# Weighted sums divided on GpSimd for four jobs at a time, masks behind both score products, and a feed-forward without a loop

### What does this kernel compute?

```python
def attention(x):                 # x is layer-normed before
    q = (x @ wq)                  # 8 heads of 128, 2 key/value groups
    k = (x @ wk_down) @ wk_up     # latents of 32
    v = (x @ wv_down) @ wv_up
    scores = causal(q @ k.T * 128 ** -0.5)
    return (softmax(scores) @ v) @ wo
def ffn(x):                       # x is layer-normed before
    h = silu(x @ w1.T * s1) * (x @ w2.T * s2)
    h = gelu(h @ h1.T * sh1)
    h = gelu(h @ h2.T * sh2)
    return h @ w3.T * s3
x = x + layernorm(attention(layernorm(x)))
x = x + layernorm(ffn(layernorm(x)))
```

### What does the change do?

- At the end of a job VectorE takes the reciprocal straight from the turned sums, and sums the three parts into `y_lat`, undivided. GpSimd multiplies `y_lat` by the reciprocals, in one instruction for four jobs (512 elements per partition): of the first batch at step 23 of the head, of the second at step 3 of the next head. In the last head it does so job by job.
- The note of whether a low weight is other than zero becomes a maximum of absolute values, one column for each head (`w_cut`); one comparison is added in the last head.
- In a pair wider than 512, the products with the mask come behind both score products, not each behind its own.
- The four passes of the feed-forward's loop are written out. In each group, the projection of the next group's attention output (L200, 16 products) moves from between the second and the third of four slices of the gated layer to behind the fourth.

```diff
+WEIGH = 3
-        sums = sb("sums", [P, TPG, VW], F32)
-        rden = sb("rden", [P, TPG], F32)
+        rden = sb("rden", [P, BATCH * KT], F32)
...
+                def weigh(h, first, jobs):
+                    tiles = slice(first * TPG, (first + jobs) * TPG)
+                    pool.wait_ge(y_read, FREE_Y + h * JOBS + first + jobs)
+                    y = W["y"][:, tiles, ds(h * LAT, LAT)]
+                    pool.tensor_tensor(y, y, rden[:, tiles].unsqueeze(2).to_broadcast([P, jobs * TPG, LAT]), ALU.mult)\
+                        .then_inc(y_weighed, 1)
...
+                        if h and p == WEIGH:
+                            weigh(h - 1, QG, QG)
+                        if not last and p == STEPS // BATCH + WEIGH:
+                            weigh(h, 0, QG)
+                        if last and (job := ended(p - WEIGH)) is not None:
+                            weigh(h, job, 1)
+                        if last and p == STEPS - 1:
+                            weigh(h, JOBS - 1, 1)
...
                 def weigh_sum(job, h):
-                    dve.wait_ge(y_chain, FREE_SUMS + 2 * (h * JOBS + job))
+                    tiles = slice(job * TPG, (job + 1) * TPG)
                     dve.wait_ge(sums_ready, h * JOBS + job + 1)
-                    dve.tensor_reduce(sums[:, :, :], turned_sums[job % 2][:, :, 0:VC].rearrange("p t (n c) -> p t c n", n=VPARTS),
+                    if h:
+                        dve.wait_ge(y_weighed, BATCH * (h - 1) + job // QG + 1)
+                    dve.reciprocal(rden[:, tiles], turned_sums[job % 2][:, :, LAT])
+                    parts = turned_sums[job % 2][:, :, 0:VC].rearrange("p t (n c) -> p t c n", n=VPARTS)
+                    dve.tensor_reduce(W["y"][:, tiles, ds(h * LAT, LAT)], parts[:, :, 0:LAT, :],
                                       AX.X, ALU.add).then_inc(y_read, 1)
-                def weigh_denominator(job, h):
...
-                def weigh_divide(job, h):
...
-                            dve.scalar_tensor_tensor(out=W["w_cut"][:, :], in0=W["w_lo"][:, part].bitcast(F32),
-                                                     scalar=0.0, in1=W["w_cut"][:, :], op0=ALU.not_equal,
-                                                     op1=ALU.max).then_inc(cut_noted, 1)
+                            dve.tensor_reduce(W["w_cut"][:, h:h + 1], W["w_lo"][:, part].bitcast(F32), AX.X,
+                                              ALU.max, apply_absolute_value=True).then_inc(cut_noted, 1)
...
+                    apart = pair.width > GT
                     for kt, q0, at, diagonal in pair.tiles:
...
-                        if diagonal:
-                            last = pe.matmul(s_t[k % 2][:, at:at + P], W["identb"][:, :], mask_k[:, :],
-                                             start=False, stop=True)
+                        if diagonal and not apart:
+                            last = mask(at)
+                    for kt, q0, at, diagonal in pair.tiles:
+                        if diagonal and apart:
+                            last = mask(at)
...
         def groups(eng, body):
-            with eng.Fori(0, GROUPS // 2) as i:
+            for i in range(GROUPS // 2):
...
                         for m in range(MT):
-                            if m == 2:
-                                pe.wait_ge(nrm_ready, j + 1)
-                                F.project(pe, j + 1, psX)
                             if m >= 2:
                                 pe.wait_ge(prod_done, MT * j + m - 1)
                             for n, w in enumerate(("w1", "w2")):
                                 product(ring[2 * m % 4 + n][:, :], w, 0, m, xh[:, :], xl[:, :], True, True)\
                                     .then_inc(in_ready, 1)
+                        pe.wait_ge(nrm_ready, j + 1)
+                        F.project(pe, j + 1, psX)
```

More of the change, by code:

```diff
@@ L93, in layer @@
         W["w_lo"] = sb("ffn_w_lo", [P, FFN_COLS], F32R)
-        W["w_cut"] = sb("ffn_w_cut", [P, FFN_COLS // HEADS], BF16)
+        W["w_cut"] = sb("ffn_w_cut", [P, HEADS], F32)
         W["ones"] = sb("ones", [P, 1], F32)
@@ L400, in _ @@
                 pool.memset(W["ones"][:, :], 1.0)
-                pool.memset(W["w_cut"][:, :], 0.0)
                 pool.memset(zeros[:, :, :, :], 0.0)
@@ L700, in attend @@
         sums_ready = sem("sums_ready")
-        y_chain = sem("y_chain")
+        y_weighed = sem("y_weighed")
         y_read = sem("y_read")
-        y_done = sem("y_done")
-        FREE_MAX, FREE_ST, FREE_P, FREE_Y, FREE_SUMS = 2, 2, NP_BUF, 2, 1
+        FREE_MAX, FREE_ST, FREE_P, FREE_Y = 2, 2, NP_BUF, 2
         def turns(p, h, last):
@@ L764, in _ @@
                 for j in range(2):
-                    sp.wait_ge(y_chain, FREE_SUMS + 2 * ((HEADS - 1) * JOBS + j + 1))
+                    sp.wait_ge(y_weighed, BATCH * (HEADS - 1) + j + 1)
                     F.load_y(sp, j, j)
@@ L852, in _ @@
                 dve.sem_inc(y_read, FREE_Y)
-                dve.sem_inc(y_chain, FREE_SUMS)
                 def maximum(n, h):
@@ L878, in weigh_sum @@
                 def weigh_sum(job, h):
-                    dve.wait_ge(y_chain, FREE_SUMS + 2 * (h * JOBS + job))
+                    tiles = slice(job * TPG, (job + 1) * TPG)
                     dve.wait_ge(sums_ready, h * JOBS + job + 1)
-                    dve.tensor_reduce(sums[:, :, :], turned_sums[job % 2][:, :, 0:VC].rearrange("p t (n c) -> p t c n", n=VPARTS),
-                                      AX.X, ALU.add).then_inc(y_read, 1)
-                def weigh_denominator(job, h):
-                    dve.wait_ge(y_read, FREE_Y + h * JOBS + job + 1)
-                    dve.reciprocal(rden[:, :], sums[:, :, LAT]).then_inc(y_chain, 1)
-                def weigh_divide(job, h):
[L889 to L893, removed]
+                    if h:
[3 more added lines that the diff above has]
+                    dve.tensor_reduce(W["y"][:, tiles, ds(h * LAT, LAT)], parts[:, :, 0:LAT, :],
+                                      AX.X, ALU.add).then_inc(y_read, 1)
                 def last_chunks(p, last):
@@ L903, in body @@
                             maximum(n, h)
-                        if (job := ended(p - 3)) is not None:
-                            weigh_divide(job, h)
                         if p < TAIL and (job := ended(p - 2)) is not None:
@@ L914, in body @@
                                 take_rest(dve, h * STEPS + k, rest_dve)
-                        if p < TAIL and (job := ended(p - 2)) is not None:
-                            weigh_denominator(job, h)
                         for n in last_chunks(p, last):
@@ L936, in body @@
                             dve.wait_ge(cut_noted, HEADS)
+                            dve.tensor_scalar(W["w_cut"][:, :], W["w_cut"][:, :], 0.0, None, ALU.not_equal)\
+                               .then_inc(cut_noted, 1)
+                            dve.wait_ge(cut_noted, HEADS + 1)
                             dve.reduce_max(F.cut[:, :], W["w_cut"][:, :], AX.X).then_inc(F.cut_found, 1)
@@ L979, in scores_k, with mask @@
                     pe.wait_ge(exp_done, number + 1)
+                    bank = s_t[k % 2]
+                    def mask(at):
+                        return pe.matmul(bank[:, at:at + P], W["identb"][:, :], mask_k[:, :], start=False, stop=True)
+                    apart = pair.width > GT
                     for kt, q0, at, diagonal in pair.tiles:
                         width = GT - q0
-                        last = pe.matmul(s_t[k % 2][:, at:at + width], ks[pair.e][:, kt * P:(kt + 1) * P],
+                        last = pe.matmul(bank[:, at:at + width], ks[pair.e][:, kt * P:(kt + 1) * P],
                                          qs[pair.e][:, pair.g * GT + q0:(pair.g + 1) * GT],
                                          start=True, stop=not diagonal)
-                        if diagonal:
-                            last = pe.matmul(s_t[k % 2][:, at:at + P], W["identb"][:, :], mask_k[:, :],
-                                             start=False, stop=True)
+                        if diagonal and not apart:
[3 more added lines that the diff above has]
+                            last = mask(at)
                     last.then_inc(st_ready, 1)
```

### Where does the old version spend its time?

One profiled execution on the slowest core, in us unless ns is written; L12 is line 12 of the kernel. 1 busy time (PEld: TensorE's weight loads), 2 busy tenths in 40 slices (PEclk: granted clock), 3 DMA queues, 4 the chain that ended last, 5 costly groups with the idle time before them and its releaser, 6 DMA issues. The chain is left out here.

```text
span 939.7 us, 14281 instructions
## 1 busy us (share of the span) xinstructions
PE 861.7 (92%) x4510; PEld 603.0 (64%) x4510; DVE 716.5 (76%) x1815; ACT 540.6 (58%) x754; POOL 651.4 (69%) x491
## 2 busy tenths in 40 slices
PE   5848999999999999999999999999987999999994
PEld 4424666666666666666666666666655877777773
DVE  7947688788788788788887878878874677776664
ACT  2520556556565565556655656555553777777773
POOL 3630988888898888988888889888872344444332
PEclk9975899999999999999999999999997999999998
DMA  5678030421303303033041230322001000000001
GB/s 141 188 217 296 17 85 1 101 52 34 85 16 85 76 26 85 19 83 85 1 101 31 55 85 16 86 58 73 1 1 46 23 35 32 13 29 27 33 33 46
DMA packets 25753, 59.08 MB, mean 63 GB/s; under 512 B 4704, under 2 KB 13920, under 8 KB 22368
## 3 DMA queue, kind: packets, MB, share of 16 engines
q1 hardware_dynamic: 25696, 58.35, 22.8%
HBM read 37.32 MB, written 14.20 MB: 55 GB/s over the span
## 5 line engine op out<-in xcount | busy, mean ns | idle before, releaser
L733 POOL TENSOR_TENSOR rest<-prob 128x896 f16<-128x896 f32 (+2 forms) x315 | 511.9, 1649 | 106.6 <-ACT prob L816 105.1
L816 ACT ACTIVATE prob<-s_t 128x1024 f32<-128x1024 f32 (+1 forms) x320 | 286.6, 896 | 226.9 <-PE s_t L982 122.0
L864 DVE TENSOR_REDUCE mpart<-s_max 128x1 f32<-128x512 f32 x384 | 259.3, 687 | 75.6 <-PE s_max L971 71.2
L971 PE MATMUL s_max<-ks,qs 96*128 96x512 f32 (+3 forms) x640 | 290.7, 459 | 26.0 <-DVE mpart L864 17.5
L1023 PE MATMUL acc<-prob,vs 128*99 128x512 bf16 (+3 forms) x640 | 225.2, 357 | 3.7 <-ACT qs L802 2.5
L1025 PE MATMUL acc<-rest,vs 128*99 128x512 f16 (+3 forms) x640 | 214.6, 346 | 0.0
L982 PE MATMUL s_t<-qs,ks 128*128 128x512 f32 (+3 forms) x640 | 200.8, 387 | 0.4 <-ACT prob L816 0.4
L971 PEld LDWEIGHTS s_max<-ks,qs 96*128 96x128 f32 x640 | 124.5, 196 | 75.4 <-DVE mpart L864 35.7
L860 DVE CUSTOM_DVE_ANT_0 s_max<-s_max,mask_q 128x128 f32<-128x128 f32 (+3 forms) x256 | 126.4, 494 | 35.0 <-PE s_max L971 33.9
L982 PEld LDWEIGHTS s_t<-qs,ks 128*128 128x128 f32 x640 | 121.6, 195 | 10.0 <-issue 0.6
L1025 PEld LDWEIGHTS acc<-rest,vs 128*99 128x99 bf16 x640 | 80.6, 126 | 45.0 <-issue 0.7
(11 more groups left out here) (136 smaller groups left out, 999.9 us busy)
## 6 DMA issues: line engine op xcount, KB each, us to landing
ks<-k_parts SPq DMA_DIRECT2D x48, 256.0 KB, 6.4
qs<-q_parts SPq DMA_DIRECT2D x46, 256.0 KB, 4.2
vs<-v_parts SPq DMA_DIRECT2D x16, 396.0 KB, 4.8
ql<-y_lat SPq DMA_DIRECT2D x12, 512.0 KB, 2.9
q_parts<-qh SPq DMA_DIRECT2D x16, 256.0 KB, 2.2
q_parts<-ql SPq DMA_DIRECT2D x2, 2048.0 KB, 14.8
ffn_w_raw<-in_ffn_w SPq DMA_DIRECT2D x8, 352.0 KB, 3.1
out<-f_res SPq DMA_DIRECT2D x8, 256.0 KB, 2.3
```

Of the source, the lines that this page charges most:

```text
L733: eng.tensor_tensor(rest[n][:, 0:width], prob[n][:, 0:width], prob[n][:, :].bitcast(BF16)[:, 1::2][:, 0:width], ALU.subtract).then_inc(don ...
L816: act.activation(prob[k % NP_BUF][:, 0:width], s_t[k % 2][:, 0:width], ACT.Exp, scale=ESCALE).then_inc(exp_done, 1)
L864: dve.reduce_max(found, scores, AX.X).then_inc(max_done, 1)
L971: pe.matmul(bank[:, 0:width], qs[e][0:SROWS, q:q + P], ks[e][0:SROWS, c * GT:c * GT + width], start=True, stop=True).then_inc(smax_ready, 1)
```

### How fast was the old version?

| what | value |
|---|---|
| median of 3 runs | 941.75 us (941.7 to 943.85) |
| the profiled execution | 941.51 us, span 939.7 us |
| whole span, busy | PE 861.7 us (92%), DVE 716.5 (76%), POOL 651.4 (69%), ACT 540.6 (58%) |
| attention, 200 to 400 us | PE 193.61 us, DVE 164.80, POOL 173.25, ACT 115.61; granted clock 1.00 |
| feed-forward, 740 to 800 us | PE 58.29 us, DVE 40.71, POOL 22.29, ACT 45.88; granted clock 1.00 |
| PE's waits, 100 to 720 us, for the masked maximum (L860) | 2.7 us, 15 times |
| PE's waits, 100 to 720 us, for `rest` of POOL (L733) | 1.2 us, once |
| PE's waits, 730 to 935 us, for `f_full` of DVE (L1242) | 2.7 us, 7 times |
| PE's waits, 730 to 935 us, for `f_lo` of POOL (L1164) | 0.6 us, 3 times |

### Faster or slower?

New time over old: 0.9615, so faster.

The changed kernel takes 905.91 us (905.2 to 906.94, 4 runs) against 941.73 us before on the same chip: 35.8 us less, ratio 0.9615, 95% interval 0.9598 to 0.9632. The range of the prediction ended at 915 us: faster was right, the size was not.

What follows compares the result with a forecast made beforehand. The prediction took TensorE to bound the kernel throughout, so only its gaps and its own order could give time. Its terms summed as 941.75 - 14 + 3 - 4 - 1 = about 926 us, range 915 to 936.

Steps and rivals of the forecast that it cites:

- TensorE bounds the attention, and its gaps are waits for the row maxima: Attention: TensorE busy 193.61 of 200 us; most gaps wait for row maxima, 15.6 us plain and 2.7 us masked.
- The division on VectorE waits for GpSimd: Ends of attention jobs: the division, 72.9 us in 64 instructions of 1139 ns, probably stands behind GpSimd's subtraction.
- Of 18.3 us of waits, 14 are gained: Attention: taking the division off VectorE gains 14 of 18.3 us of TensorE's waits for maxima; sum and reciprocal stay.
- GpSimd costs 3 us through late `rest`: Attention, step 3: GpSimd's added work, about 20 us, comes right behind the weights' split; 3 us charged for late `rest`.
- The rival, in which GpSimd sets the pace and the time is 948 us: Attention: 14 multiplications each delay `rest` by their whole length and subtractions stretch, about 948 us; chance of slower 0.05.
- The masks give 4 us: Wide masked pairs: the second weight load hides behind the first product, 0.04 to 0.1 us in 64 pairs, some 4 us.
- The feed-forward gives 1 us net: Feed-forward: projection fills the wait before the first hidden layer, but the third gated slice waits for its bank; 1 us net.
- The loop gives nothing much: Feed-forward: writing out the loop gains nothing much, since TensorE shows no gap at a pass's end.

### Why the kernel became faster, and why the prediction fell short

The main cause is that a multiplication on VectorE with both inputs in SBUF stood, once for each job, behind whatever GpSimd was running, and the row maxima that TensorE needs stood behind it. Before, the 64 divisions took 1139 ns on average, and 291 ns in the two cases that started while GpSimd was idle; the other 62 ended 145 to 153 ns after the end of the GpSimd instruction that was running when they started. With the division alone put back on VectorE, job by job, the kernel took 931.91 us in place of 905.91. With the division left on GpSimd and a 128x1 multiplication for each job added on VectorE, it took 942.37 us; that instruction needs about 150 ns alone and took 1304 ns. So the wait is the cost, not the 128 elements.

The Trainium skill, "SBUF — State Buffer", section "Who interferes with whom", states it as a rule: a VectorE instruction with two SBUF inputs contends with a GpSimd instruction that reads SBUF, and `tensor_reduce` does not on trn2. The traces agree: the divisions end with GpSimd's instructions, while the row maximum, a `tensor_reduce` whose input lies in PSUM, took 687 ns before and 690 after, with GpSimd busier. The note on the low weights shows it with an input in SBUF: at the same place under a running GpSimd subtraction, its old form with two SBUF inputs took 1515 to 1519 ns in all eight heads, and the `tensor_reduce` that replaced it 874 to 876.

Point by point:

- **TensorE bounds the attention, and its gaps are waits for the row maxima.** Right. The wait for the plain maximum fell from 15.6 us to 2.6 us, and 200 us of attention hold 1,142 products in place of 1,086.
- **The division on VectorE waits for GpSimd.** Right; it was called probable, and the ends of the 62 instructions show it.
- **Of 18.3 us of waits, 14 are gained.** This is the step that failed most: the division alone was worth 26.0 us, as that much came back when it alone was put back. The idle time ahead of these products did fall about as forecast, but it was the wrong price. The waits that a profile shows as idle time are a lower bound. A product of 512 columns is recorded as busy for 0.39 us while the next starts 0.23 us after it, so the first 0.16 us of a wait lie under the modelled end of the product before, and shorter waits do not show at all. The distances from the start of the product before to the start of each `s_max` product fell by 24.1 us over the attention (104.8 to 80.7 us in all), while their idle time fell by 16.2 us (26.0 to 9.8). With the division put back the distances rose to 105.3 us and the time by 26.0 us, but the idle time shown by about 15.
- **GpSimd costs 3 us through late `rest`.** Wrong: the wait for `rest` was 1.2 us, once, before and 1.3 us, once, after. The 22 multiplications took 18.0 us, and GpSimd's idle time ahead of its subtractions fell from 106.6 to 66.6 us. The rival, in which GpSimd sets the pace and the time is 948 us, fell with it; how its 948 us add up was not said.
- **The masks give 4 us.** Right in kind and nearly in size: 2.8 us in time when put back alone, 3.6 us by the count of products, 2.7 us by the length of the attention.
- **The feed-forward gives 1 us net.** Mis-sized: the place of the projection was worth 6.7 us. The third slice of the gated layer does wait for its bank, by 0.58 us in the group of tokens read, as the prediction said. But with the projection in its old place three gaps of together 1.1 us followed in the group, of which the idle time showed 0.6, and a group took 25.9 us in place of 25.0; the prediction had priced the old waits by idle time alone, 2.7 and 0.6 us in all groups together.
- **The loop gives nothing much.** Right: with the loop back the kernel took 904.9 us in place of 905.91.

With the measured terms (gains of 26.0, 0, 2.8 and 6.7 us in place of 14, -3, 4 and 1) the sum of the prediction gives 941.75 - 35.5 = 906 us.

Part of the gain is a matter of number and not of engine. With the same 22 multiplications, 14 of them for four jobs at a time, on VectorE in place of GpSimd the kernel took 914.6 us, 8.7 us more: fewer and longer instructions regain most of the gain, and the move to GpSimd the rest. In that run the fourteen long ones hardly met GpSimd's subtractions, and cost by their own 0.68 us.

One thing stays open: in the hidden layers of the feed-forward, products without a wait started 233 ns apart on average in the kernel before, and 228 to 229 ns in the changed kernel, with its loop put back, and with its projection put back. Neither of the two, undone alone, brings the 233 ns back.

### What carries over to other kernels?

Where VectorE feeds the bounding engine, look at each of its two-input SBUF instructions: if its length varies widely and its end follows the end of a GpSimd instruction by a fixed time, it costs a wait whatever its size, and it should be fewer, elsewhere, or in a form that does not wait. Price TensorE's waits by the distance between the starts of its products and not by the idle time shown, which was 16 us where 24 were lost. Independent work put in front of a dependent layer is worth more than the same work put where it only fills a shorter wait: 6.7 us here for moving 16 products in each group.

### What did the runs show of the hardware?

- A VectorE multiplication of one column took 1304 ns on average beside a busy GpSimd, and about 150 ns when it had nothing to wait for.
- The wait goes both ways: a GpSimd subtraction that started under a VectorE instruction with two SBUF inputs took 2.24 us in all eight cases, where the median of its size is 1.89.
- Such a wait need not end with the GpSimd instruction that was running: one lasted 5.39 us, through four that followed each other closely. The Trainium skill's page "SBUF — State Buffer", section "Summary: rules for kernel authors", has the second to issue blocked until the first finishes; for 61 of the 64, which ended 13 to 18 ns after the first did, that holds, and for this one the measurement decides.
- What held VectorE up at the end of a job cost the kernel about a third to seven tenths of its length: 26.0 us for 73.7 us of divisions, 36.5 us for 83.5 us of one-column multiplications, and in a head about 1 us for two instructions of 0.68 us.
